# A chunked retention block and a sparse FFN in one kernel: output projection of the heads of two steps ago, and other DMA queues for the turned rows

**Profiler page.** The page is one execution under the profiler, slowest core; times in us unless marked ns, Lnnn a source line. Parts: engine busy times, 40 slices in busy tenths (PEclk is TensorE's granted clock), DMA queues, the critical chain, the costliest instruction groups (busy, mean ns, idle before and its releaser), DMA issues. The chain is left out here.

```text
span 2728.2 us, 33113 instructions
## 1 busy us (share of the span) xinstructions
PE 2549.2 (93%) x12164; PEld 2093.0 (77%) x12164; DVE 1752.9 (64%) x2508; ACT 726.1 (27%) x1041; POOL 928.2 (34%) x946
## 2 busy tenths in 40 slices
PE   6888888988898888999999999999999999999999
PEld 5766777777777766888788788888788878878887
DVE  6655555566666557665555555577787688776667
ACT  3222222233233322121131212222322232232222
POOL 1344444444444421242423424322222222232223
PEclk8999888999999999999999999999999999999999
DMA  5455555676676663977868778686578567645654
GB/s 183 139 187 187 185 185 184 195 202 192 193 205 199 197 193 112 331 244 260 293 231 297 229 262 301 216 295 211 185 264 284 186 226 268 237 185 197 231 207 137
DMA packets 353710, 594.30 MB, mean 218 GB/s; under 512 B 140464, under 2 KB 236848, under 8 KB 339760
## 3 DMA queue, kind: packets, MB, share of 16 engines
q1 hardware_dynamic: 308944, 543.91, 59.0%
q10 hardware_dynamic: 44640, 48.78, 5.5%
HBM read 447.89 MB, written 144.70 MB: 217 GB/s over the span
## 5 line engine op out<-in xcount | busy, mean ns | idle before, releaser
L452 PE MATMUL ps<-XCh,WU 128*128 128x512 f32 x1512 | 590.1, 390 | 11.7 <-DVE U L1420 9.1
L453 PE MATMUL ps<-XCl,WU 128*128 128x512 f32 x1512 | 589.0, 390 | 0.0
L454 PE MATMUL ps<-XCh,WU 128*128 128x512 f32 x1512 | 588.8, 389 | 0.0
L794 POOL TENSOR_TENSOR hh<-C 128x512 f32<-128x512 f32 x108 | 152.1, 1408 | 808.9 <-ACT C L1016 808.9
L785 POOL TENSOR_TENSOR UTl<-hh,UTh 128x512 fp32r<-128x512 f32 x216 | 293.6, 1379 | 338.1 <-ACT UTh L979 338.1
L452 PE MATMUL ps<-WD,UTh 128*128 128x512 f32 x864 | 338.2, 391 | 11.1 <-DVE res L1356 9.8
L452 PEld LDWEIGHTS ps<-XCh,WU 128*128 128x128 f32 x1512 | 284.2, 188 | 74.9 <-DVE U L1420 10.7
L454 PE MATMUL ps<-WD,UTl 128*128 128x512 f32 x864 | 337.5, 391 | 0.0
L453 PE MATMUL ps<-WD,UTh 128*128 128x512 f32 x864 | 337.4, 391 | 0.0
L452 PE MATMUL ps<-Wh,hTh 128*128 128x512 f32 x768 | 305.8, 398 | 28.3 <-DVE hTl L1071 14.2
L454 PEld LDWEIGHTS ps<-XCh,WU 128*128 128x128 f32 x1512 | 284.3, 188 | 59.1
(11 more groups left out here) (145 smaller groups left out, 3815.9 us busy)
## 6 DMA issues: line engine op xcount, KB each, us to landing
WU<-wu_dram SPq DMA_DIRECT2D x108, 1792.0 KB, 7.4
WD<-wd_dram SPq DMA_DIRECT2D x216, 512.0 KB, 5.5
qk_dram<-rs SPq DMA_DIRECT2D x32, 512.0 KB, 4.1
sums<-qk_dram SPq DMA_DIRECT2D x128, 128.0 KB, 2.7
on_dram<-sc ACTq DMA_DIRECT2D x31, 512.0 KB, 2.6
sums<-on_dram ACTq DMA_DIRECT2D x124, 128.0 KB, 3.5
xT_dram<-stage SPq DMA_DIRECT2D x56, 256.0 KB, 4.9
stage<-xT_dram SPq DMA_DIRECT2D x56, 256.0 KB, 8.6
```

The lines of the kernel that those rows point to most:

```text
L452: pe.matmul(dst, lh, rh, start=start, stop=False, skip_group_check=True)
L453: pe.matmul(dst, lh, rl, start=False, stop=False, skip_group_check=True)
L454: return pe.matmul(dst, ll, rh, start=False, stop=stop, skip_group_check=True)
L794: pool.tensor_tensor(hh[:, s % 2, u, 1], C21[:], C22[:], ALU.mult).then_inc(hh2_ok, 1)
```

**Timings so far.**

| | before |
|---|---|
| median of 3 runs | 2727.41 us (2715.04 to 2734.22) |
| the profiled execution, time | 2729.96 us |
| its span | 2728.2 us |
| TensorE busy, share of the span | 2549.2 us, 93% |
| VectorE, ScalarE, GpSimd busy | 64%, 27%, 34% |
| 60 to 1100 us: TensorE busy, granted clock, DMA share | 909.82 of 1040 us, 0.95, 0.60 |
| 1100 to 2728 us: TensorE busy, granted clock, DMA share | 1603.35 of 1628 us, 1.00, 0.68 |

**Task.**

```python
def attention(x):                       # x = layernorm(input)
    h = rmsnorm(x, attn_norm_w)
    q, k, v, g = h @ q_w, h @ k_w, h @ v_w, h @ g_w      # 8 heads, 64 wide (q, k) and 128 wide (v, g)
    q, k = rope(q) * 64 ** -0.5, rope(k)
    # for each batch, chunk by chunk, with a state S of each head:
    #   o = (q k^T * decay mask) v + (q * decay) S;   S = decay * S + (k * decay)^T v
    o = rmsnorm(o, gnorm_w) * silu(g)
    x = o @ o_w + x
    gate, y = split(rmsnorm(x, mlp_norm_w) @ gate_w)     # 2 x 1408
    return x + (silu(gate) * y) @ down_w

def ffn(x):                             # x = layernorm(input), hidden width 2048
    h = silu(x @ w_gate) * (x @ w_up)
    return keep_two_largest_of_four(h) @ w_down

x = x + attention(layernorm(x)); out = x + ffn(layernorm(x))
```

**Patch.** The output projection in step t takes the heads of step t - 2 instead of t - 1. VectorE scales and turns the heads of step t - 1 inside step t, after it has turned q, k and the next rows; before, it did so at the end of the step that made them. The store and the load of q and k are issued by ScalarE, those of the heads and of the next rows by SP. The gating by the heads' norm is split in two halves, the row statistics of the next step come ahead of rope, and the first rounding of a weight job moves from the end of a step to the start of the next. x1 has four slots instead of two. The step functions, cut to their core:

```diff
             qk_blocks = qk_flat.rearrange("p (q b i) -> p b q i", q=4, i=32)
-            on_blocks = rs_flat.rearrange("p (q b i) -> p b q i", q=4, i=32)
-            h_rows, h_turned, hT_in_place = sums[:, 2, 1], sums[:, 3, 0], sums[:, 2, 0]
+            on_blocks = qk_blocks
+            h_rows, h_turned, hT_in_place = qk_flat[:, 0:D], sums[:, 3, 0], sums[:, 2, 0]
+            x1_slots = (*(x1[:, b] for b in range(B - 1)), sums[:, 2, 1])
...
+            def turn_h(t):
+                sp.wait_ge(h_turn, t)
+                sp.dma_start(h_dram[t].rearrange("a j q n -> (a j) (q n)"), h_turned).then_inc(h_out, 16)
+
+            def land_h(t):
+                sp.wait_ge(h_out, 16 * t)
+                sp.wait_ge(hT_lo, t)
+                load_turned(sp, hT_in_place, h_dram[t], hT_in)
+
+            def turn_on(t):
+                sp.wait_ge(on_turn, 2 * t + 2)
+                sp.dma_start(on_dram[t].rearrange("a j q n -> (a j) (q n)"), sc_flat).then_inc(on_out, 16)
+
+            def land_on(t):
+                sp.wait_ge(on_out, 16 * t + 16)
+                need(sp, onT_lo, 2 * t)
+                load_turned(sp, onT, on_dram[t], onT_in)
...
-            turn_qk(0)
-            load_x(2)
-            for t in range(STEPS - 3):
-                job = second_job(t + 1)
+            for t in range(STEPS):
+                job = second_job(t)
                 if job is not None:
                     store_job(job, 0)
                     load_raw_down(job)
-                turn_qk(t + 1)
-                store_x2(t)
-                if t + 2 == JOB_STEP:
+                if t == STEPS - 2:
+                    sp.wait_ge(x2_out, 16 * (STEPS - B))
+                    sp.wait_ge(job_out, job_stored(JOBS, -1))
+                    load_first_xn()
+                if t + 1 < STEPS:
+                    turn_h(t + 1)
+                if t:
+                    turn_on(t - 1)
+                if t + 1 < STEPS:
+                    land_h(t + 1)
+                if t + 1 == JOB_STEP:
                     sp.wait_ge(w_lo, NP1)
                     load_raw(0)
                 if job is not None and job + 1 < JOBS:
                     load_raw(job + 1)
+                if t:
+                    land_on(t - 1)
+                if t + 2 < STEPS:
+                    load_x(t + 2)
+                if t > 1:
+                    store_x2(t - 2)
+                if t == STEPS - 2:
+                    sp.wait_ge(x2_out, 16 * (STEPS - 3))
+                    load_last_xn()
                 if job is not None:
                     store_job(job, 1)
-                load_x(t + 3)
-            turn_qk(STEPS - 2)
-            sp.wait_ge(x2_out, 16 * (STEPS - 3))
-            sp.wait_ge(job_out, job_stored(JOBS, -1))
-            load_first_xn()
-            store_x2(STEPS - 3)
-            turn_qk(STEPS - 1)
...
             norm_scalars(0)
-            norm_scalars(1)
-            keep_k(0)
-            head_scalars(0)
-            for t in range(1, STEPS):
+            for t in range(STEPS):
                 if second_job(t) is not None:
-                    pool.wait_ge(on_ok, t)
                     job_rest(second_job(t), 0)
+                if t:
+                    head_scalars(t - 1)
                 if t + 1 < STEPS:
                     norm_scalars(t + 1)
                 keep_k(t)
...
                 if first_job(t) is not None:
                     job_combos(first_job(t))
-                head_scalars(t)
-                if t == STEPS - 2:
+                if t == STEPS - 1:
                     first_xn_scalars()
+            head_scalars(STEPS - 1)
...
+            def turn_qk(t):
+                act.wait_ge(qk_turn, 2 * t + 2)
+                act.dma_start(qk_dram[t].rearrange("a j q n -> (a j) (q n)"), rs_flat).then_inc(qk_out, 16)
+
+            def land_qk(t):
+                act.wait_ge(qk_out, 16 * t + 16)
+                need(act, qT_ok, t)
+                need(act, kT_ok, t)
+                load_turned(act, qkT, qk_dram[t], qkT_in)
 
...
             def step(t, first, last):
-                if not first:
-                    turn_on(t - 1)
+                if t > 1:
+                    on_round(t - 2)
+                if second_job(t) is not None:
+                    job_round(second_job(t), 0)
                 if first:
                     split_pieces(act, 8, 11, True)
                 act.wait_ge(v_ps, t + 1)
                 act.copy(v[:].rearrange("p h e -> p (h e)"), ps[:, 2:4].rearrange("p a n -> p (a n)")).then_inc(v_ok, 1)
                 if first:
                     split_pieces(act, 11, 12, True)
-                else:
-                    on_round(t - 1)
+                turn_qk(t)
+                act.wait_ge(g_ps, 2 * t + 1)
+                act.activation(gates(0), ps[:, 4].rearrange("p (r a e) -> p r a e", a=2, e=DV), ACT.Silu).then_inc(sg_ok, 1)
                 if second_job(t) is not None:
                     job_round(second_job(t), 1)
-                act.wait_ge(g_ps, 2 * t + 1)
-                act.activation(gates(0), ps[:, 4].rearrange("p (r a e) -> p r a e", a=2, e=DV), ACT.Silu).then_inc(sg_ok, 1)
                 if first:
-                    act.wait_ge(tab_in, 48)
                     split_pieces(act, 12, 14, True)
+                land_qk(t)
                 act.wait_ge(g_ps, 2 * t + 2)
                 act.activation(gates(1), ps[:, 5].rearrange("p (r a e) -> p r a e", a=2, e=DV), ACT.Silu).then_inc(sg_ok, 1)
-                if not last:
-                    turn_h(t + 1)
                 act.wait_ge(qkT_in, 64 * t + 64)
                 act.copy(qT.rearrange("p r (a i) -> p r a i", i=32), by_head(qkT)[:, 0:PAIRS]).then_inc(qT_ok, 1)
                 if not last:
-                    land_h(t + 1)
                     hT_round(t + 1)
+                else:
+                    on_round(t - 1)
                 if first_job(t) is not None and first_job(t) < JOBS2:
                     scale_raw(first_job(t))
                 if first:
                     split_pieces(act, 14, NP1, True)
+                squares = rs[:].rearrange("p (a h) e -> p a (h e)", a=2)
                 act.wait_ge(o_ps, t + 1)
-                act.wait_ge(qk_out, 16 * t + 16)
-                act.activation(rs[:].rearrange("p h e -> p (h e)"), ps[:, 2:4].rearrange("p a n -> p (a n)"),
-                               ACT.Square, scale=DV ** -0.5).then_inc(osq_ok, 1)
-                if first_job(t) is not None:
-                    job_round(first_job(t), 0)
+                act.activation(squares[:, 1], ps[:, 3], ACT.Square, scale=DV ** -0.5).then_inc(osq_ok, 1)
+                act.wait_ge(og_ok, 2 * t + 1)
+                act.activation(squares[:, 0], ps[:, 2], ACT.Square, scale=DV ** -0.5).then_inc(osq_ok, 1)
...
+            def scale_heads(t, dst):
+                dve.wait_ge(ors_ok, t + 1)
+                heads = ors[:].rearrange("p (h a b) -> p h a b", a=1, b=1)
+                split = lambda a: a.rearrange("p h (q i) -> p h q i", i=32)
+                dve.tensor_tensor(dst, split(sc[:]), heads.broadcast_to([P, H, 4, 32]), ALU.mult).then_inc(on_ok, 1)
+
+            def turn_heads(t):
+
+                dve.wait_ge(h_turn, min(t + 2, STEPS - 1) if isinstance(t, int) else t + 2)
+                scale_heads(t, on_blocks)
+                dve.wait_ge(on_ok, t + 1)
+                for a in range(2):
+                    dve.transpose(sc_flat[:, 512 * a:512 * a + 512], qk_flat[:, 512 * a:512 * a + 512]).then_inc(on_turn, 1)
+
+            def step(t, c, b, first=False, last=False, update=True):
+                later = lambda n: not isinstance(t, int) or t >= n
+                if not last:
+                    stats(t + 1)
+                    dve.wait_ge(stat, t + 2)
+                if later(2):
+                    onT_rest(2 * t - 2)
+                if not last:
+                    aggregate()
+                if last:
+                    xn_stats(BSUB - 1, BSUB)
+
                 dve.wait_ge(qk_ps, t + 1)
                 qkp = ps[:, 0:2].rearrange("p a (h d) -> p (a h) d", d=DK)
                 cos = tab[:, COS:COS + CH * DK].rearrange("p (c d) -> p c d", d=DK)[:, bass.ds(c, 1), :]
                 sin = tab[:, SIN:SIN + CH * DK].rearrange("p (c d) -> p c d", d=DK)[:, bass.ds(c, 1), :]
...
+                if later(3):
+                    dve.wait_ge(x2_out, 16 * (t - 2))
                 dve.tensor_tensor(rc[:], qkp, cos.broadcast_to([P, 2 * H, DK]), ALU.mult).then_inc(rope_prod, 1)
                 dve.tensor_tensor(rs[:, :, 0:hd], qkp[:, :, hd:DK],
                                   sin[:, :, 0:hd].broadcast_to([P, 2 * H, hd]), ALU.mult).then_inc(rope_prod, 1)
...
                                   sin[:, :, hd:DK].broadcast_to([P, 2 * H, hd]), ALU.mult).then_inc(rope_prod, 1)
                 dve.wait_ge(rope_prod, 3 * t + 3)
                 dve.tensor_tensor(rc[:], rc[:], rs[:], ALU.add).then_inc(rope_sum, 1)
-                if not last:
```

(165 more changed lines are left out.)

15 lines of the change are left out of this document (removed).

**Outcome.** The kernel now needs 2.6% less time.

| | before | after |
|---|---|---|
| median | 2723.72 us (2715.04 to 2734.22, 4 runs) | 2653.89 us (2645.21 to 2657.35, 4 runs) |
| ratio after / before | | 0.9737, 95% interval 0.9693 to 0.9781 |
| span of the profiled execution | 2728.2 us | 2650.3 us |
| first to last scores product | 47.0 to 1055.0 us | 44.7 to 980.5 us |

The change makes the kernel 70 us faster. The last two numbers are the first and last starts of the line that makes the scores (L1521 before, L1532 after): 1008.0 against 935.8 us for the same 31 steps, 32.5 against 30.2 us a step. These 72 us are all but a few of the 78 us between the spans, so the gain lies in the chunk stage.

A forecast was written before the change was run, and what follows sets the result against it. The prediction took TensorE to set the pace in the chunk stage, the only stage touched. Removing 3.7 us of waits in about 30 steps, with 0.5 us left in each, gave 2727 - 112 + 15 = 2630 us, range 2590 to 2692 us.

The forecast's parts named there:

- this wait would vanish: TensorE's stop for the split heads at the output projection, 48.2 us from 260 to 1000 us, was to disappear.
- The wait for the next rows: TensorE's wait for the next rows (hTl), 12.3 us from 260 to 1000 us; most of it was to go.
- the term of 0.5 us of waiting left in each step: Chunk stage: packed transfers and ScalarE rounds between q and k's store and load may leave 0.5 us waiting, 15 us in all.
- the risk of a slower kernel at 2 us more a step: q and k's load behind ScalarE's rounding: arrival at 510.7, not 508.7, gives 2772 us; slower by over 1%: chance 0.06.
- A steadier clock might give a little back: A possible small extra gain from a steadier clock, given no size and not in the sum.
- the 3.2 us forecast (3.7 less 0.5): TensorE's waits for heads, q and next rows, 3.7 us of a 32.2 us step, less 0.5 us left waiting.
- the q and k chain decides: Without the heads' wait TensorE stops at the scores instead, so q and k go first; rope can start 3 us earlier.

**Why the prediction was right, and where its size was off.**

The kernel became 72 us faster by the ratio (0.9737 of 2727 us); forecast were 97 us, 2630 us, in a range of 2590 to 2692 us.

- **The main cause of the gain: TensorE no longer stops for the heads in the middle of its step.** The forecast said that this wait would vanish, and it did: 61.5 us between 60 and 940 us before, nothing after. With the extra step for the heads kept, but the DMA queues and the order on VectorE and GpSimd put back, the kernel still took 2682.5 us, some 45 us less than before. The smaller moves of the change were in that kernel too, and no run has the extra step alone.
- **The wait for the next rows was to go mostly, and it went:** 12.2 us in that stretch, then none. With the queues put back (heads ahead of rope in both kernels) the time rose by 51 us and TensorE waited 33.1 us for these rows. Whether their queue or the place of their load in ScalarE's order did it was not told apart.
- **The step that failed is the term of 0.5 us of waiting left in each step.** It rested on q and k being there near the time TensorE reaches the scores. Measured were 2.7 us of idle time a step, nearly all of it at the scores. Rope does start as soon as its products are there, as forecast, but q and k then needed 15.9 us in one step and 20.0 us in the next, not some 15.6. The forecast had the ScalarE rounding between store and load inside these 0.5 us, and as the risk of a slower kernel at 2 us more a step. It did not count the wait for a store in front of that rounding, 3.63 us in the step of 20.0 us. It also set q's arrival against TensorE's without the 0.7 us from the start of the copy to the first scores product, which its own rows show (508.72 and 509.39).
- **What stands in the way is the round trip of the weight jobs, with GpSimd's first rests in it.** A job prepares a weight of the second stage: ScalarE rounds a piece, GpSimd makes its rests (the weight less its rounded value), SP stores it, and ScalarE's next rounding, ahead of q's copy, waits for that store to land. GpSimd's heads' and norm scalars stand behind the same rests, and VectorE's copy of k behind those. With the first rests cut to 8 of 512 columns the kernel took 2576.9 us. With GpSimd kept as long busy by powers on 8 columns it took 2640.6 us. So 64 us of the rests' cost is GpSimd's time in this chain. ScalarE's wait for the store behind it was 20.1 us with the 8 columns, 66.7 us with the powers and 61.8 us with the change. How the 64 us split between this branch and the scalars' was not tested.
- **The rests also slow VectorE, which the forecast did not see at all.** Rope's sum went from 1227 to 1584 ns and each scaling of q and k from 689 to 1112 ns on average. Taking only this away brought 13 us, at the edge of what the runs resolve. With the scalars ahead of the rests these rows took 1770 and 1587 ns, and the kernel 33 us more.
- **"A steadier clock might give a little back" was too small.** A stop of 3.49 us for the heads left TensorE at half its clock for the next 13 products. Over the 31 steps TensorE's busy time fell by 27 us (880.6 to 853.6) and its idle time by 45 us (127.4 to 82.2). That makes the 2.3 us a step that were measured; the 3.2 us forecast (3.7 less 0.5) were all idle time.
- **Part of the hit was luck.** Of the 45 us of idle time, 11.5 us were a single stop near the end of the stage, behind a load for the second stage, which the forecast's rows (up to 1000 us) do not reach. Without these and the 27 us of busy time the kernel would have taken about 2692 us, the upper end of the range.
- **That the heads must stand behind q and k, because "the q and k chain decides", was too strong.** With the heads ahead of rope again, and GpSimd's order of before, the kernel took 2630.9 us, 23 us less than the change. Rope then starts 1 to 2 us later, but the rests fall beside rope's products, which read PSUM, and the rows stay at 1291 and 737 ns. GpSimd's order alone does not explain it, since alone it cost 33 us. How the 23 us split between the missing collision and the earlier scalars was not settled.

The runs form a chain from the kernel before to the changed one: extra step for the heads and the smaller moves, -45 us; queues, -51 us; VectorE's and GpSimd's new order, +23 us; together -73 us.

**What to carry to other kernels.**

When a wait on the busiest engine is taken away, ask what else runs in a round trip of about the same length: here a side job (weights made for a later stage) shared ScalarE's and GpSimd's order with the critical chain, and its store's landing took the place of the wait. Before moving helper work on GpSimd, look at what VectorE does in the same microseconds; beside operations with a PSUM input it was free, beside those with two SBUF inputs it cost both. And when a stop of TensorE goes, count the slower products behind it as well: here a stop of 3.49 us cost another 2.6 us, and one of 7.20 us no more than that.

**What the runs showed of the hardware.**

- **A GpSimd subtraction and a VectorE operation with two SBUF inputs took turns.** Rope's sum took 2.60 us instead of 1.23 beside two GpSimd subtractions, which took 4.04 us instead of 3.1; the two scalings behind it took 2.53 instead of 1.29 us. One of rope's products (one input in PSUM) took 1.19 us beside two such subtractions (3.06 us). The Trainium skill, page "SBUF — State Buffer", section "SBUF: two separate sides", states that a VectorE operation with two SBUF inputs and a GpSimd operation that reads SBUF take a shared pair of ports in turn, each for the whole instruction. The subtractions agree, for 1.23 us and one subtraction of 1.4 to 1.5 us make the 2.60 us.
- **GpSimd's powers of 8 columns did not hold VectorE up.** They too read SBUF, but rope's sum kept its 1.23 us inside a pair of them of 3.51 us. "For the whole instruction" does not hold for them; the measurement decides:

```profile
677.12 3.51 POOL L785 TENSOR_TENSOR bl<-pool_c 128x8 fp32r<-128x8 f32 x2 [6.70 <-ACT stage L912]
677.17 1.23 DVE L1273 TENSOR_TENSOR rc<-rc,rs 128x1024 f32<-128x1024 f32 x1
```

- **A small GpSimd power is slow:** 1.65 us for 128x8 numbers when nothing is in its way, longer than the subtraction of 128x512 numbers (1.46 us).
- **A long stop cost TensorE its clock for what followed:** granted 1.00 before the 3.49 us stop, 0.50 for the 5.7 us behind it. Of two steps of the changed kernel, the one behind a stop of 7.20 us was busy 29.45 us, the one behind 0.40 us 26.86 us.
